# Expert phase run inside the graph phase of a graph-and-expert kernel

**Profiler page.** The page is one execution under the profiler, slowest core; times in us unless marked ns, Lnnn a source line. Parts: engine busy times, 40 slices in busy tenths (PEclk is TensorE's granted clock), DMA queues, the critical chain, the costliest instruction groups (busy, mean ns, idle before and its releaser), DMA issues.

```text
span 545.3 us, 14737 instructions
## 1 busy us (share of the span) xinstructions
PE 486.9 (89%) x3329; PEld 397.0 (73%) x3330; DVE 431.5 (79%) x1996; ACT 329.7 (60%) x692; POOL 364.1 (67%) x417
## 2 busy tenths in 40 slices
PE   2799999999999999999850899999999999999992
PEld 1577676676667667667520799999999999999992
DVE  5889999999999999999741677777777777777762
ACT  1467877877787787787630555555555555555550
POOL 3336888888888888888772155466666666665664
PEclk9999999999999999999995899999999999999997
DMA  9923233333323423211114232222222222222110
GB/s 224 263 79 100 76 111 115 89 97 114 111 77 108 119 79 105 83 38 36 40 61 109 71 92 82 80 77 84 80 80 80 76 80 77 82 83 82 41 39 15
DMA packets 68978, 48.17 MB, mean 88 GB/s; under 512 B 9011, under 2 KB 64567, under 8 KB 68928
## 3 DMA queue, kind: packets, MB, share of 16 engines
q1 hardware_dynamic: 57824, 29.16, 20.5%
q0 software_dynamic: 8448, 17.52, 9.5%
q10 hardware_dynamic: 2656, 0.92, 0.7%
HBM read 29.42 MB, written 18.66 MB: 88 GB/s over the span
## 4 chain that ended last, share of the span: by engine, by line
PE 44%; POOL 32%; issue 16%; DVE 4%; DMA 2%; ACT 1%; POOLq 0%; ACTq 0%; SPq 0%; DVEq 0%
POOL table L422 19%; POOL pow_out L405 8%; PE ps_h L590 6%; PE ps_h L591 6%; PE ps_h L592 6%; PE ps_f L600 5%; PE ps_g L600 5%; PE ps_a L600 5%; PE ps_u L600 5%; PE ps_x L581 3%; POOL rows L410 3%; POOL rows L419 1%; DMA adj_in<-in_adj_dram 1%; DMA table<-rows,index 1%; POOL out_dram L450 1%
## 5 line engine op out<-in xcount | busy, mean ns | idle before, releaser
L450 POOL DMA_INDIRECT out_dram<-result,token x136 | 135.1, 993 | 78.5 <-DVE result L1044 50.8
L422 POOL DMA_INDIRECT table<-rows,index x128 | 129.8, 1014 | 35.5 <-issue 35.2
L736 ACT ACTIVATE hidden<-ps_h,b_col 128x512 f32<-128x512 f32 x136 | 93.3, 686 | 91.3 <-PE ps_h L592 91.1
L687 ACT ACTIVATE hidden<-ps_h,b_col 128x512 f32<-128x512 f32 x128 | 84.8, 695 | 34.0 <-PE ps_h L516 33.9
L405 POOL TENSOR_TENSOR pow_out<-pow_in,minus_half 128x8 f32<-128x8 f32 x32 | 53.5, 1671 | 30.7 <-DVE pow_in L870 30.2
L590 PE MATMUL ps_h<-yhat_hi,w_hi 128*128 128x512 f32 x136 | 65.3, 480 | 1.6 <-DVE yhat_lo L1006 1.5
L514 PE MATMUL ps_h<-x2hat_hi,w_hi 128*128 128x512 f32 x128 | 56.7, 443 | 7.0 <-DVE x2hat_lo L804 5.2
L486 PEld LDWEIGHTS ps_f<-adj_t,xhat 128*128 128x128 f32 x256 | 33.4, 204 | 33.0 <-issue 30.7
L591 PE MATMUL ps_h<-yhat_lo,w_hi 128*128 128x512 f32 x136 | 54.4, 400 | 0.0
L592 PE MATMUL ps_h<-yhat_hi,w_lo 128*128 128x512 f32 x136 | 53.9, 396 | 0.0
L515 PE MATMUL ps_h<-x2hat_lo,w_hi 128*128 128x512 f32 x128 | 50.8, 397 | 0.0
(11 more groups left out here) (134 smaller groups left out, 1167.3 us busy)
## 6 DMA issues: line engine op xcount, KB each, us to landing
rows_b<-table SPq DMA_DIRECT2D x132, 69.5 KB
x_in<-in_x_dram SPq DMA_DIRECT2D x32, 256.0 KB, 3.1
adj_in<-in_adj_dram SPq DMA_DIRECT2D x32, 256.0 KB, 3.7
out_dram<-result,token POOLq DMA_INDIRECT x136, 2.3
wd_sb<-in_L_ffn_Wd_dram SPq DMA_DIRECT2D x4, 512.0 KB, 7.9
table<-rows,index POOLq DMA_INDIRECT x128, 2.5
bd_all<-in_L_ffn_bd_dram SPq DMA_DIRECT2D x1, 512.0 KB, 5.8
table<-filler SPq DMA_DIRECT2D x5, 69.5 KB, 3.7
```

Source lines behind the costliest of these rows:

```text
L422: pool.indirect_dma_start(table, bass.IndirectOffsetOnAxis(ap=index[:, g.slot, t:t + 1], axis=0), rows[:, g.slot, t], None).then_inc(scatt ...
L450: pool.indirect_dma_start(out_rows, bass.IndirectOffsetOnAxis(ap=token[:, q.slot, t:t + 1], axis=0), result[:, q.slot, t], None, bounds_ch ...
L687: act.activation(hidden[:, 0, c], ps_h[c % 2][:], ACT.Gelu, bias=b1_col[:, c:c + 1]).then_inc(h_sb, 1)
L736: act.activation(hidden[:, q.slot2, c], ps_h[c % 2][:], ACT.Gelu, bias=b1_col[:, c:c + 1]).then_inc(bh_sb, 1)
```

**Timings so far.**

| | before |
|---|---|
| measured time, median of 3 runs | 549.18 us (548.15 to 549.44) |
| profiled execution, its own time | 547.01 us |
| its span | 545.3 us |
| busy: TensorE, weight load | 486.9 us (89%), 397.0 us (73%) |
| busy: VectorE, ScalarE, GpSimd | 431.5 us (79%), 329.7 us (60%), 364.1 us (67%) |
| DMA | 48.17 MB, 88 GB/s over the span |

**Task.**

```python
def gnn(node_features, adj_matrix, W, b):            # on _layernorm(x)
    degree = jnp.sum(adj_matrix, axis=-1)
    d_inv_sqrt = jnp.power(degree, -0.5)
    d_inv_sqrt = jnp.where(jnp.isinf(d_inv_sqrt), 0.0, d_inv_sqrt)
    norm_adj = adj_matrix * d_inv_sqrt[:, :, None] * d_inv_sqrt[:, None, :]
    transformed = jnp.einsum('bnf,of->bno', node_features, W) + b
    return jax.nn.relu(jnp.einsum('bnm,bmo->bno', norm_adj, transformed))

def ffn(x, W1, b1, Wg, bg, Wd, bd):                  # on _layernorm(x)
    xf = x.reshape(-1, 128)
    H = jax.nn.gelu(xf @ W1 + b1, approximate=False)
    probs = jax.nn.softmax(H @ Wg + bg, axis=-1)
    assign = jnp.argmax(probs, axis=-1)
    out = jnp.zeros_like(xf)
    for e in range(8):
        y = H @ Wd[e] + bd[e]
        out = out + jnp.where((assign == e)[:, None], probs[:, e:e + 1] * y, 0.0)
    return out

x = x + gnn(_layernorm(x), adj)
x = x + ffn(_layernorm(x))
```

**Modification.** The two phases become one sequence of passes. A pass does one group, as before, and then one quad whose number lies 11 below the pass's. Passes -1 to 10 have only groups, passes 11 to 31 a group and a quad, passes 32 to 35 the last stages of the last groups and a quad, later ones only quads. The tiles can no longer be listed at the end: every second pass VectorE picks eight full tiles (two quads) out of those that are already in the table, in ten dependent steps set between the other work; the part tiles of the last rows are picked after the last group, for quads 30 to 33. The sync queue loads a quad's tiles three passes ahead, after the scatters that they need. Mixing writes the same PSUM bank as the transposes of the adjacency, and the four results of a quad share one bank. The groups and the quads share the bank of the row transposes and the two banks of the hidden layer, each waiting for the other's reader. Not shown: the renamed arguments, the split of the probability and normalising helpers into steps, and set-up constants.

```diff
-UA, UB = 6, 6
+UNROLL = 6
+UA, UB = UNROLL, UNROLL
+PICK = 2
+AHEAD = PICK * T
+LAG = 11
+FULL_QUADS = GROUPS - 2
...
+        FIRST, LOOP, LOOP_END, END = -1, LAG + 3, LAG + 3 + 2 * UNROLL, QUADS + LAG + 2
+        def run(eng, body):
+
+            for c in range(FIRST, LOOP):
                 body(0, c)
-            with eng.Fori(0, (A_END - A_LOOP) // UA) as k:
-                for j in range(UA):
...
+            with eng.Fori(0, (LOOP_END - LOOP) // UNROLL) as k:
+                for j in range(UNROLL):
+                    body(k, LOOP + j)
+            for c in range(LOOP_END, END):
                 body(0, c)
...
-            return Step(UB, k, c)
+            return Step(UB, k, c - LAG)
...
+            def scattered_upto(q, g):
+
+                sp.wait_ge(picked, q.picks)
+                if q.slot % PICK:
+                    return
+                for n in range(PICK) if not (q.fixed and q.n == 0) else range(-2, PICK):
+                    h = g(n)
+                    if h:
+                        sp.wait_ge(scattered[h.slot], 16 * T * (h.nth + 1))
+
...
+                if q := quad(k, c + 3):
+
+                    scattered_upto(q, lambda n: group(k, c + 3 - LAG + 2 + n))
+                    if q.fixed and q.n == FULL_QUADS:
+                        sp.wait_ge(fill_in, 16 * (1 + E))
+                    after(sp, res_ok, T * (q.n - UB + 1))
                     load_tiles(sp, q, range(T))
...
             def body(k, c):
+                if q := quad(k, c - 2):
+                    store(q)
...
-                    last = pe.matmul(ps_f[:, t * P:(t + 1) * P], xhat[:, t], adj_t[:, t], start=True, stop=True)
...
+                    last = pe.matmul(ps_a[:, t * P:(t + 1) * P], xhat[:, t], adj_t[:, t], start=True, stop=True)
...
+            def experts(q):
+                if q.fixed and q.n == 0:
+                    pe.wait_ge(experts_in, 16 * HC)
+                pe.wait_ge(picked, q.picks)
+                cols = [expert_column(pe, q, t) for t in range(T)]
+                pe.wait_ge(bh_sb, HC * (q.n + 1))
+                after(pe, res_ok, T * q.n)
+                for t in range(T):
+                    for c in range(HC):
+                        last = pe.matmul(ps_y[:, t * D:(t + 1) * D], hidden_q[:, q.slot2, c, t * P:(t + 1) * P],
+                                         wd_sb[:, c, bass.ds(cols[t], D)], start=(c == 0), stop=(c == HC - 1))
+                last.then_inc(y_ps, 1)
+
             def body(k, c):
                 cur, two, three = (group(k, c + d) for d in (0, -2, -3))
+                prevq, curq, nextq = (quad(k, c + d) for d in (-1, 0, 1))
                 if two:
...
+                    x2_transposes(two, curq)
                 if cur:
                     adj_transposes(cur)
                 if isinstance(k, int) and c == 0:
...
                 if three:
                     logits(three)
                 if two:
...
+                    hidden_chunk(two, 0, prevq)
+                    hidden_chunk(two, 1, prevq)
                 if cur:
                     linear(cur)
                 if two:
...
+                    hidden_chunk(two, 2, prevq)
+                    hidden_chunk(two, 3, prevq)
+                if nextq:
+                    yhat_transposes(nextq, two)
+                if curq:
+                    hidden_b(curq, 0, two)
+                    hidden_b(curq, 1, two)
+                if prevq:
+                    experts(prevq)
+                if curq:
+                    hidden_b(curq, 2, two)
+                    hidden_b(curq, 3, two)
...
+                if curq:
+                    tanh(curq)
+                    for t in range(COPIED_BIASES):
+                        copy_bias(curq, t)
                 if two:
                     gelu(two, 0)
...
                     gelu(two, 1)
                 if cur:
                     relu(cur)
                 if two:
                     gelu(two, 2)
                     gelu(two, 3)
...
+                if nextq:
+                    yhat_copy(nextq)
+                if curq:
+                    gelu_b(curq, 0)
+                    gelu_b(curq, 1)
                 if nxt:
...
+                    normalize1(nxt)
+                if curq:
+                    gelu_b(curq, 2)
+                    gelu_b(curq, 3)
+
+            run(act, body)
...
+                if two:
+                    low2(two)
...
+                if nextq:
+                    low_part(nextq)
...
-            link(dve.tensor_tensor(count_f[:], base[0:T, :], region0[0:T, :], ALU.subtract))
-            link(dve.tensor_scalar(count_i[:], count_f[:], float(P - 1), None, ALU.add))
-            link(dve.tensor_scalar(ntile_i[:], count_i[:], P.bit_length() - 1, None, ALU.logical_shift_right))
-            link(dve.tensor_copy(ntile_f[:], ntile_i[:]))
...
+            def pick(j, q, part, step):
+
+                if step == 0:
+                    dve.wait_ge(row_ok, GROUPS if part else q.n + PICK + 2)
+                    after(dve, picked, j)
+                    dve.tensor_tensor(waiting[:], base[0:T], first_row[:, 0:E], ALU.subtract).then_inc(pick_step, 1)
+                elif step == 1:
+                    dve.wait_ge(pick_step, 10 * j + 1)
+                    rows_needed = part_rows if part else whole_rows
+                    dve.tensor_tensor(has_tile[:], waiting[:].rearrange("p (e a) -> p e a", a=1).to_broadcast(
+                        [T, E, AHEAD]), rows_needed[:], ALU.is_ge).then_inc(pick_step, 1)
+                elif step == 2:
+                    dve.wait_ge(pick_step, 10 * j + 2)
+                    dve.tensor_reduce(tiles_of[:], has_tile[:], AX_X, ALU.add).then_inc(pick_step, 1)
+                elif step == 3:
+                    dve.wait_ge(pick_step, 10 * j + 3)
+                    dve.tensor_tensor_scan(upto[:, 1:E + 1], ones8[:], tiles_of[:], 0.0, ALU.mult, ALU.add
+                                           ).then_inc(pick_step, 1)
+                elif step == 4:
+                    dve.wait_ge(pick_step, 10 * j + 4)
+                    dve.scalar_tensor_tensor(upto_row[:], upto[:], -float(P), first_row[:], ALU.mult, ALU.add
+                                             ).then_inc(pick_step, 1)
+                    dve.tensor_tensor(passed[:], place_no[:].rearrange("p (b a) -> p b a", a=1).to_broadcast(
+                        [T, PICK, E]), upto[:, 1:E + 1].rearrange("p (a e) -> p a e", a=1).to_broadcast(
+                        [T, PICK, E]), ALU.is_ge)
+                    dve.tensor_scalar(upto_cut[:], upto[:], float(AHEAD), None, ALU.min).then_inc(pick_step, 1)
+                elif step == 5:
+                    dve.wait_ge(pick_step, 10 * j + 6)
+                    dve.tensor_tensor(jump[:], upto_row[:, 1:E + 1], upto_row[:, 0:E], ALU.subtract
+                                      ).then_inc(pick_step, 1)
+                    dve.tensor_tensor(taken[:], upto_cut[:, 1:E + 1], upto_cut[:, 0:E], ALU.subtract)
+                    dve.tensor_reduce(tile_e[:], passed[:], AX_X, ALU.add).then_inc(pick_step, 1)
+                elif step == 6:
+                    dve.wait_ge(pick_step, 10 * j + 7)
+                    dve.tensor_tensor(jumped[:], passed[:], jump[:].rearrange("p (a e) -> p a e", a=1).to_broadcast(
+                        [T, PICK, E]), ALU.mult)
+                    dve.wait_ge(pick_step, 10 * j + 8)
+                    dve.scalar_tensor_tensor(first_row[:, 0:E], taken[:], float(P), first_row[:, 0:E],
+                                             ALU.mult, ALU.add).then_inc(pick_step, 1)
+                    dve.tensor_scalar(tile_col[:, bass.ds(q.n, PICK)], tile_e[:], float(E - 1), float(D),
+                                      ALU.min, ALU.mult)
+                elif step == 7:
+                    dve.wait_ge(pick_step, 10 * j + 9)
+                    dve.tensor_reduce(tile_r[:], jumped[:], AX_X, ALU.add).then_inc(pick_step, 1)
+                elif step == 8:
+                    dve.wait_ge(pick_step, 10 * j + 10)
+                    dve.scalar_tensor_tensor(tile_r2[:], tile_r[:], upto_row[:, 0:1], place_row[:], ALU.add, ALU.add
+                                             ).then_inc(pick_done, 1)
+                else:
+                    dve.wait_ge(pick_done, j + 1)
+                    dve.tensor_scalar(tile_row[:, bass.ds(q.n, PICK)], tile_r2[:], float(E * REGION), None, ALU.min
+                                      ).then_inc(picked, 1)
+
...
+            def pick_step_of(k, c, step):
+
+                if isinstance(k, int) and c < PICK + 5:
+                    return
+                if c % PICK == (PICK + 5) % PICK and not (isinstance(k, int) and c > GROUPS + 3):
+                    q = Step(UB, k, c - PICK - 5)
+                    pick(q.picks - 1, q, False, step)
 
             def body(k, c):
...
+                far, nxt, one, two, three, four = (group(k, c + d) for d in (2, 1, -1, -2, -3, -4))
```

(137 more changed lines are left out.)

339 lines of the change are left out of this document (125 added, 214 removed).

**Forecast.** TensorE was taken as near full in both phases, VectorE also in group passes. Removing the gap between phases gains 26 us, merged passes lose 9: 17 off, 532 us; a removed drain wait makes it 530, range 514 to 550.

**After the run.** The kernel now needs 21.9% more time.

The changed kernel takes 668.66 us (667.14 to 671.3, 4 runs) against 548.88 us for the kernel before: ratio 1.219, 95% interval 1.214 to 1.224. The profiled execution is the longest of the four; its span is 669.5 us, 124.2 us more than before.

The account below looks back on a forecast made before the run.

Parts of the forecast that it names:

- a full sum of busy times: Merged pass: VectorE 14.4 us (group 7.40, quad 5.13, issue 0.57, picks 1.3), TensorE 14.3 us; apart 14.63 us, so no gain.
- 0.57 us of such time for VectorE: Quad's work on VectorE in a merged pass: 0.57 us of issue ahead of the biases, added to 5.13 us busy.
- The clock: Between the two phases: removing the stretch of low granted clock (0.61 in its second half) gains about 4 us.
- the seam: Between group and quad phases, 260 to 310 us: removing 22 us idle TensorE and about 4 us low clock gains 26 us.
- The merged pass at 15.1 us: Passes with a group and a quad: about 15.1 us against 14.63 us apart, 21 x 0.45 = 9 us lost.
- The strongest way to a slower time: Merged passes: crossed waits on shared banks stretch them beyond 15.9 us; at 16.3, 35 us lost, 558 us; slower 0.11.
- Group-only passes: The 11 group passes run alone: a group pass taken as 180 us / 23 = 7.83 us, no change predicted.
- the picks: VectorE in merged passes: 16 small instructions every second pass, at about 0.165 us each, 1.3 us a pass.
- TensorE was full on both sides of the seam: Both phases before: TensorE busy 209.90 of 220 us in group passes and 220.00 of 220 us in quads.

**Why the prediction was wrong.**

The main cause of the 120 us is that a merged pass, one group and one quad, takes 18.8 us where a group and a quad had taken 14.8 us: 80 of the 124 us by which the profiled execution is longer lie in the 20 merged passes. Two limits hold the pass there, one just behind the other. First, TensorE reads the quad's four column numbers into registers in a row, directly ahead of the expert matmuls and behind a wait for ScalarE; this lengthens quads alone as well, from 6.8 to 8.9 us. Second, yhat, the normalised rows of a quad, is held once, which ties VectorE and TensorE into a ring. With the register loads spread among the matmuls the kernel took 632.6 us instead of 668.7, with yhat held twice 660.7, and with both 588.2, its merged pass 15.8 us.

- **Loads that order work in a full sum of busy times.** The prediction added busy times, 14.3 us of TensorE and 14.4 us of VectorE a pass, and set the pass a little above them. Measured, VectorE was busy 13.2 and TensorE 15.5 us of the 18.8. Register loads are in no engine's busy time: the prediction counted 0.57 us of such time for VectorE and none for TensorE. In the trace of the changed kernel four of TensorE's start 0.73 us apart and leave it idle 2.3 us in a merged pass. The kernel before had as many, one at a time behind other matmuls, and they cost nothing there: TensorE was busy 220 of 220 us. The same four loads put in a row into the kernel before, with nothing merged and the quad's four tiles as one block behind them, took it from 548.9 to 641.1 us. The block is not to blame: with it whole and the loads spread, TensorE was busy 41.8 of 42 us with quads alone. The Trainium skill, page "Advanced Engine Details and Errata", section "Sequencer Loop", says that other engine instructions can be read and queued while a control instruction executes. The traces agree only as far as a sequencer gets ahead: here it stood at a wait until 318.11 us, and had only work up to 319.24 us queued ahead of loads that ended at 321.1.
- **The clock.** The prediction counted the clock as a gain of about 4 us at the seam. It became a loss: the mean granted clock is 0.945 after 0.976. An estimate from these means and the spans, 0.055 x 669.5 - 0.024 x 545.3, puts it at 24 us; TensorE's busy time, 522.2 us after 486.9 for the same instructions, rose by more, but busy time next to a gap grows at full clock too. The block behind the gap takes 3.83 us where the granted clock is 1.00 (the 2.4 GHz level, 303.6 to 307.5 us) and 5.46 us where it is 0.75 and 0.63 in the two halves of the block, so part of the time at 1.2 GHz, and ahead of either block TensorE had idled about 2.3 us. In the kernel before with the loads in a row the clock makes about 20 of the 92 us; at a granted clock of 1.00 a quad took 8.9 us there instead of 6.8, and TensorE was busy 7.3 us of it for the instructions that had taken 6.8. The Trainium skill, page "TensorE: Matmul & The Clock Gate", section "HAM oscillation", tells of a kernel whose clock falls again in each turn of its loop because of the wait in it; these traces agree that a loop with a gap can do so, here in 8 of the 15 merged passes from 148 to 415 us, with gaps of 1.8 to 2.4 us.
- **The merged pass at 15.1 us, "with four engines handing over in a fixed order".** This is the term of the sum that was mis-sized: 18.8 us measured. The prediction compared each engine's sum with the others and did not walk the order in which they release each other. Walked, it is a ring: from the row transposes at the start of a pass TensorE does hidden chunks until the quad's transposes, nearly 9 us; only then may VectorE overwrite yhat, and from there it needs 9.1 us to x2hat, the normalised rows of the group, which the next row transposes wait for. With the loads spread and the ring whole the pass was 17.9 us, with the ring cut 15.8 us.
- **The strongest way to a slower time**, crossed waits stretching the pass to 16.3 us and the kernel to 558 us, had the right direction and far too small a size. It named the shared transpose, hidden and mixing banks. The ring that counted is a tile in SBUF held once, which was not among them. The larger part, the loads (36 us alone, 72 us once yhat was held twice), needs no crossed wait at all. What the shared banks cost was not tried.
- **Group-only passes were taken as unchanged.** They went from 8.1 to 9.6 us. (The prediction's 7.83 us counts 23 passes in 180 us; by their transposes 20 passes take 159.9 us, 8.0 each.) The low part of x2hat, what ScalarE's rounded copy of the transposed rows leaves over, stood ahead of VectorE's statistics in the changed kernel, where VectorE stands still 0.6 us for that copy. With it alone put back behind them the kernel took 658.1 us, and 8 of the 13.7 us that nine such passes had lost came back. Of the other 5.7 us, 4.3 us lie in passes 7 and 9, the first two in which VectorE picks tiles (in pass 9 it also normalises the first quad). With the low part back, the pick of pass 7 holds VectorE from 70.3 to 72.7 us, in a pass in which it is busy 9.6 of 9.9 us. The prediction had priced the picks, at 1.3 us a pass, and put them in merged passes only. No run took the picks out.
- **The seam.** The prediction took 26 us off for it. Even in the kernel with both limits gone (loads spread, yhat held twice), the stretch from pass 31 to the end took 586.2 - 432.3 = 153.9 us, where the same work before, seam and all, comes to 151.4 us. One part of that is a new wait: the sync queue writes eight fillers, one into each expert's region of the table, which need the last counts, ahead of the loads of a quad of full tiles; in the changed kernel VectorE waits 8.2 us for these rows, and in the kernel with both limits gone it waits 8.7 us and TensorE idles 9.7 us at the same quad. No run moved the fillers; where the rest of the 26 us went is open. And the merged passes had nothing to win: at their best, 15.8 us, they cost 1.0 us more than a group and a quad apart, as each phase before already kept TensorE 95% or 100% busy.

The prediction's reading that TensorE was full on both sides of the seam was right. It should have bounded the gain at the seam alone and asked of every new place in the order what each engine has queued there.

**What to carry to other kernels.**

Two phases that each keep the same engine full have nothing to share except the gap between them; so the gap's length bounds the gain before anything is added. A queue that serves both phases must not put what waits for the last input (here the fillers) ahead of work that is ready. In a merged pass, add to the busy times what a sequencer does between instructions, register loads above all, and walk the ring of releases through every tile held once: here a tile that VectorE writes and TensorE frees in the middle of their passes made the two halves add up. Place register loads one at a time behind queued work, and when one cure gives less than the idle time it removes, look for the next limit right behind it before dropping the cure.

**What the runs showed of the hardware.**

A register load from an SBUF tile shows as 0.30 us in TensorE's sequencer, but four in a row, with their register operations and bounds checks, start 0.73 us apart. Behind gaps of about 2 us ahead of a block of matmuls, once a pass, TensorE's granted clock was at its half level for part of the block in some passes and not in others: 1.06 and 1.91 us for the same eight instructions in neighbouring quads with gaps of 1.88 and 1.93 us. In the kernel before with its loads in a row this happened in 10 of 30 quads and made about 20 of the 92 us lost. The other 72 us came at full clock: 1.7 us of idle time a quad, and about 0.5 us more of busy time for the same instructions.
